# Mixture-of-experts products with weights stationary, tokens streamed, and routing weights applied on rows

### What is the reference?

```python
h = _layernorm(x) * (1 + cb) + sb
logits = h @ router_w.T                      # 32 experts
probs = softmax(logits)
rw, sel = top_k(probs, 8)
rw = rw / sum(rw)
for e in range(32):                          # w_gate, w_up: 256x96, w_down: 96x256
    w_e = sum(where(sel == e, rw, 0))
    acc += (silu(h @ w_gate[e]) * (h @ w_up[e])) @ w_down[e] * w_e[:, None]
x = x + gb * acc
```

### What does the change do?

Gate and up are computed with the weights as the stationary operand and the tokens streamed, so the hidden rows lie on partitions and the product goes into the down matmul without a transpose. A block is now 128 hidden rows (32 rows of each of four experts, by a new order of the weights on the host) with all 256 tokens; the first group's three blocks are run per tile of 128 tokens, so there are 6 narrow and 21 full blocks. The routing weights, which now differ along columns, are repeated over 128 columns for each group and transposed into PSUM, and multiplied in by VectorE. TensorE runs the first eight blocks before it needs a routing weight, and the held blocks are caught up two or three at a time. Both tiles' outputs share a PSUM bank, GpSimd waits for the second tile's normed tokens before it goes on with the weights of group 2, and ScalarE's splits are placed one to a block from block 5 on.

```diff
-HV = 3
-UNFUSED = 2
+IE = P // GE
+SUBS = [(0, b, t * P, (t + 1) * P) for t in range(QT) for b in range(GK)]
+SUBS += [(g, b, 0, Q) for g in range(1, GROUPS) for b in range(GK)]
+NS = len(SUBS)
+FIRST = QT * GK
+HELD = FIRST + 2
+SR, MR, HR = 2, 8, 4
+SPREAD_TURNS = {FIRST + GK * (g - 1): g for g in range(3, GROUPS)}
+SPREAD_TURNS.update({HELD - 1: 0, HELD + 1: 1, HELD + 3: 2})
+READY = {s: [s] for s in range(HELD + 3, NS)}
+READY.update({HELD - 1: [0, 1, 2], HELD: [3, 4, 5], HELD + 1: [6, 7], HELD + 2: [8, 9, 10]})
+DOWN = {s: [s - 2] for s in range(HELD + 4, NS + 2)}
+DOWN.update({HELD: [0, 1, 2], HELD + 1: [3, 4, 5], HELD + 2: [6, 7], HELD + 3: [8, 9]})
...
+TURN_FIRST = 5
...
-            def gate_up(s, k, between=None):
...
-                    last = mm3(PS[:, bank, 0:GI], h2_hi[:, c, tok], h2_lo[:, c, tok],
-                               gu_hi[g % ERING][:, c, k, :], gu_lo[g % ERING][:, c, k, :], c == 0, c == C - 1)
...
+            def gate_up(s):
+                g, b, lo, hi = SUBS[s]
+                pe.wait_ge(wlo_gu, C * (g + 1))
+                pe.wait_ge(h2lo_done, 1 if hi <= P else QT)
+                reach(pe, sil_done, s - 1)
+                rows = slice(b * P, (b + 1) * P)
+                for k in range(2):
+                    if k == 1:
+                        reach(pe, um_done, s - 1)
+                    dst = up_slot(s) if k else PS[:, BK_GATE[s % 2], 0:width(s)]
+                    for c in range(C):
+                        last = mm3(dst, gu_hi[g % ERING][:, c, k, rows], gu_lo[g % ERING][:, c, k, rows],
+                                   h2_hi[:, c, lo:hi], h2_lo[:, c, lo:hi], c == 0, c == C - 1)
+                    last.then_inc(u_done if k else g_done, 1)
+
+            def spread_weights(g):
+
+                pe.wait_ge(weighed, g + 1)
+                reach(pe, hv_done, first_sub(g))
+                for t in range(QT):
+                    last = nc.tensor.transpose(Wp[:, t * P:(t + 1) * P], w_rows[:, g % 2, t, :], id_f[:, :])
+                last.then_inc(spread, 1)
 
             def down(s):
-                g, t = divmod(s, QT)
+                g, b, lo, hi = SUBS[s]
                 pe.wait_ge(hvlo_done, s + 1)
                 pe.wait_ge(wlo_d, g + 1)
-                for k in range(GK):
-                    rows = slice(k * P, (k + 1) * P)
-                    last = mm3(PS[:, BK_OUT[t], 0:M], hvT_hi[:, s % 2, rows], hvT_lo[:, s % 2, rows],
-                               d_hi[g % ERING][:, k, :], d_lo[g % ERING][:, k, :], g == 0 and k == 0,
-                               g == GROUPS - 1 and k == GK - 1)
+                for t in range(lo // P, hi // P):
+                    tok = slice(t * P - lo, (t + 1) * P - lo)
+                    last = mm3(Op[:, t, :], hv_hi[:, s % HR, tok], hv_lo[:, s % HR, tok], d_hi[g % ERING][:, b, :],
+                               d_lo[g % ERING][:, b, :], s == 0, s == NS - 1, shared=True)
                 last.then_inc(down_done, 1)
...
-            gate_up(0, 0, between=lambda: turn_h2(1))
-            gate_up(0, 1)
-            route(1)
-            for s in range(1, STEPS + 3):
...
+            for s in range(NS):
+                if s == 1:
+                    turn_h2(1)
+                if s == GK:
+                    route(1)
+                gate_up(s)
+                if s in SPREAD_TURNS:
+                    spread_weights(SPREAD_TURNS[s])
+                for i in DOWN.get(s, []):
+                    down(i)
+            for s in range(NS, NS + 2):
+                for i in DOWN[s]:
+                    down(i)
...
+            def weigh(s):
+                g, _, lo, hi = SUBS[s]
+                dve.wait_ge(um_done, s + 1)
+                dve.wait_ge(spread, g + 1)
+                reach(dve, hvlo_done, s - 1)
+                nc.vector.tensor_tensor(hv_slot(s), um[:, s % MR, 0:hi - lo], Wp[:, lo:hi],
                                         ALU.mult).then_inc(hv_done, 1)
...
+            def finish(t):
+                dve.wait_ge(down_done, NS)
+                settle(nc.vector.tensor_tensor(y_gated[:, t, :], Op[:, t, :], gate[:, 1, :], ALU.mult))
+                nc.vector.tensor_tensor(out_sb[:, t, :], y_gated[:, t, :], x1[:, t, :], ALU.add).then_inc(out_ready, 1)
+
+            def spread_rows(g):
+                reach(dve, spread, g - 1)
+                w = picked[:, :, g * GE:(g + 1) * GE].unsqueeze(3).to_broadcast([P, QT, GE, IE])
+                nc.vector.tensor_tensor(w_rows[:, g % 2].rearrange("p t (e i) -> p t e i", i=IE), w,
+                                        winv[:, :].unsqueeze(2).unsqueeze(3).to_broadcast([P, QT, GE, IE]),
+                                        ALU.mult).then_inc(weighed, 1)
...
+            for s in range(GK + 1, NS):
+                times_up(s)
+                ready = READY.get(s, [])
+                for n, i in enumerate(ready):
+                    if n > 1:
+                        hv_low(ready[n - 2])
+                    weigh(i)
+                for i in ready[-2:]:
+                    hv_low(i)
+                if s + 1 >= first_sub(2) and s + 1 < NS and SUBS[s + 1][1] == 0:
+                    spread_rows(SUBS[s + 1][0])
...
+            pool.wait_ge(h2lo_done, QT)
             for turn in NORM_TURNS + STEP_TURNS:
                 low_expert(*turn)
```

More of the change, by code:

```diff
@@ L29 @@
 GROUPS = E // GE
-STEPS = GROUPS * QT
+IE = P // GE
 EPS = 1e-5
@@ L57 @@
 BK_ROWS = 0
-BK_GATE, BK_UP, BK_TURN = [0, 1], [2, 3], [4, 5]
+BK_GATE, BK_UP, BK_HV, BK_SPREAD = [0, 1], [2, 3], [5, 7], 4
 BK_H2 = [[0, 1], [4, 5]]
-BK_LOGIT = 6
-BK_OUT = [7, 6]
+BK_LOGIT = BK_OUT = 6
 def build(nc, x, xo, c_rows, wcols, wrows, rwT, rope, ident, maskf, wqk, wv, wo, wgu, wd, out):
@@ L95, in build @@
         rest = sb("rest", [P, QT, E])
-        picked = sb("picked", [P, QT, E])
         wsum = sb("wsum", [P, QT])
         winv = sb("winv", [P, QT])
-        w_tok = sb("w_tok", [P, QT, E])
         raw_gu = sb("raw_gu", [P, 2, C, 2, GI])
@@ L157, in build @@
         d_lo += [sb(f"d_lo{j}", [P, GK, M], F32R) for j in range(2, ERING)]
[L159 to L162, removed]
+        sil = sb("sil", [P, SR, Q])
+        um = sb("um", [P, MR, Q])
+        w_rows = sb("w_rows", [P, 2, QT, P])
+        hv_hi = sb("hv_hi", [P, HR, Q], F32R)
+        hv_lo = sb("hv_lo", [P, HR, Q], F32R)
         out_sb = sb("out_sb", [P, QT, M])
@@ L173, in build @@
         PS = ctx.enter_context(nc.psum_tensor("PS", [P, 8, T], F32))
+        picked = PS[:, BK_HV[0], Q:Q + QT * E].rearrange("p (t e) -> p t e", e=E)
         def attended(m):
@@ L260, in build @@
         sil_done = sem("sil_done")
+        um_done = sem("um_done")
+        weighed = sem("weighed")
+        spread = sem("spread")
         hv_done = sem("hv_done")
-        hv_weighed = sem("hv_weighed")
-        hv_turned = sem("hv_turned")
         hvhi_done = sem("hvhi_done")
@@ L281, in place, with first_sub, width, up_slot @@
             return QT * m + tiles(m).index(t) + 1 if m >= 0 else 0
+        def first_sub(g):
+            return FIRST + GK * (g - 1) if g > 0 else 0
+        def width(s):
+            return SUBS[s][3] - SUBS[s][2]
+        def up_slot(s):
+            return PS[:, BK_UP[s % 2], 0:width(s)]
+        def hv_slot(s):
+            return PS[:, BK_HV[s % 2], 0:width(s)]
+        Op = PS[:, BK_OUT, :].rearrange("p (t m) -> p t m", t=QT)
+        Wp = PS[:, BK_SPREAD, 0:Q]
         def own(ap):
@@ L553, in route @@
                 last.then_inc(logits_done, 1)
-            def gate_up(s, k, between=None):
-                g, t = divmod(s, QT)
[L557 to L565, removed]
-                    last = mm3(PS[:, bank, 0:GI], h2_hi[:, c, tok], h2_lo[:, c, tok],
-                               gu_hi[g % ERING][:, c, k, :], gu_lo[g % ERING][:, c, k, :], c == 0, c == C - 1)
-                    if c == 0 and between is not None:
-                        between()
-                last.then_inc(u_done if k else g_done, 1)
@@ L572, in turn_hv @@
[L572 to L577, removed]
-                for k in range(GK):
-                    last = nc.tensor.transpose(PS[:, BK_TURN[s % 2], k * P:(k + 1) * P],
-                                               hv[:, s % HV, k * P:(k + 1) * P], id_f[:, :])
-                last.then_inc(hv_turned, 1)
+            def gate_up(s):
[12 more added lines that the diff above has]
+                    last.then_inc(u_done if k else g_done, 1)
@@ L639, in split_gu @@
                     act.wait_ge(qk_done, H)
-                reach(act, u_done, QT * (g - ERING + 1))
+                reach(act, u_done, first_sub(g - ERING + 1) if g >= ERING else 0)
                 copy(gu_hi[g % ERING][:, c], raw_gu[:, g % 2, c]).then_inc(whi_gu, 1)
@@ L644, in split_d @@
                 act.wait_ge(ld_d[g % 2], 16 * (g // 2 + 1))
-                reach(act, down_done, QT * (g - ERING + 1))
+                reach(act, down_done, first_sub(g - ERING + 1) if g >= ERING else 0)
```

(57 more changed lines are left out.)

### What did one profiled run look like?

One profiled execution on the slowest core, in us unless ns is written; L12 is line 12 of the kernel. 1 busy time (PEld: TensorE's weight loads), 2 busy tenths in 40 slices (PEclk: granted clock), 3 DMA queues, 4 the chain that ended last, 5 costly groups with the idle time before them and its releaser, 6 DMA issues.

```text
span 211.1 us, 3661 instructions; the slowest of 8 cores (209.1 to 211.1 us)
## 1 busy us (share of the span) xinstructions
PE 195.7 (93%) x1196; PEld 170.8 (81%) x1196; DVE 146.1 (69%) x329; ACT 139.7 (66%) x303; POOL 125.6 (60%) x76
## 2 busy tenths in 40 slices
PE   7399999898999998999999999988989999999993
PEld 2247778786988896998888989873979999999993
DVE  1876899769976699678679769578395525252654
ACT  2481587985798997878778878778237565564230
POOL 0083738875889998995779970006037977886000
PEclk9859999999999999999999999999699999999999
DMA  5999930999103006009200000000610651620001
GB/s 145 279 268 335 316 146 5 240 284 260 59 0 99 3 9 192 0 12 318 74 3 0 2 0 3 0 3 0 183 42 0 227 221 62 243 75 0 0 3 50
DMA packets 6498, 21.96 MB, mean 104 GB/s; under 512 B 848, under 2 KB 1360, under 8 KB 6480
## 3 DMA queue, kind: packets, MB, share of 16 engines
q1 hardware_dynamic: 6480, 21.73, 33.9%
HBM read 21.46 MB, written 0.26 MB: 103 GB/s over the span
## 4 chain that ended last, share of the span: by engine, by line
PE 65%; DVE 15%; issue 6%; ACT 5%; POOL 4%; DMA 3%; SPq 1%; DVEq 0%; ACTq 0%; POOLq 0%
PE PS L378 17%; PE PS L380 16%; PE PS L379 16%; PE PS L455 5%; PE PS L385 3%; DMA id_f<-ident 3%; PE PS L441 3%; DVE sinx L908 3%; DVE sinx L909 3%; PE PS L579 3%; POOL rot_f L1153 2%; ACT prob L682 2%; POOL rot_lo L1126 2%; DVE o_lo L891 1%; DVE PS L916 1%
## 5 line engine op out<-in xcount | busy, mean ns | idle before, releaser
L1126 POOL TENSOR_TENSOR gu_lo<-raw_gu,gu_hi 128x768 fp32r<-128x768 f32 x16 | 30.0, 1888 | 23.7 <-ACT gu_hi L616 23.7
L1126 POOL TENSOR_TENSOR rot_lo<-rot_f,rot_hi 128x768 fp32r<-128x768 f32 x14 | 25.8, 1843 | 16.7 <-ACT rot_hi L616 16.7
L1153 POOL TENSOR_TENSOR rot_f<-cosx,sinx 128x768 f32<-128x768 f32 x14 | 28.9, 2062 | 3.8 <-DVE sinx L909 3.7
L1092 DVE SCALAR_TENSOR_TENSOR hv<-PS,w_tok,sil 128x96 f32<-128x96 f32 x56 | 13.9, 311 | 23.7 <-PE PS L380 23.7
L682 ACT ACTIVATE prob<-PS,negmax 128x512 f32<-128x512 f32 (+1 forms) x32 | 18.4, 578 | 14.4 <-DVE negmax L916 14.4
L905 DVE TENSOR_TENSOR cosx<-PS,rope_sb 128x768 f32<-128x768 f32 x16 | 15.3, 957 | 15.9 <-PE PS L380 15.9
L1126 POOL TENSOR_TENSOR qk_lo<-raw_qk,qk_hi 128x512 fp32r<-128x512 f32 x16 | 21.7, 1360 | 4.1 <-ACT qk_hi L616 4.0
L378 PE MATMUL PS<-gu_hi,h_hi 128*128 128x384 f32 x64 | 22.4, 350 | 0.1
L455 PE MATMUL PS<-probT,vals 128*128 128x256 f32 (+3 forms) x120 | 20.2, 311 | 2.5 <-ACT prob L682 2.5
L378 PE MATMUL PS<-h_hi,qk_hi 128*128 128x512 f32 (+1 forms) x64 | 21.8, 341 | 0.4 <-DVE sinx L909 0.2
L379 PE MATMUL PS<-gu_lo,h_hi 128*128 128x384 f32 x64 | 22.2, 347 | 0.0
(11 more groups left out here) (124 smaller groups left out, 564.6 us busy)
## 6 DMA issues: line engine op xcount, KB each, us to landing
raw_gu<-wgu SPq DMA_DIRECT2D x8, 768.0 KB, 6.0
raw_qk<-wqk SPq DMA_DIRECT2D x8, 512.0 KB, 5.5
raw_d<-wd SPq DMA_DIRECT2D x8, 384.0 KB, 6.1
raw_v<-wv SPq DMA_DIRECT2D x4, 512.0 KB, 9.9
raw_o<-wo SPq DMA_DIRECT2D x4, 512.0 KB, 11.5
wcols_sb<-wcols SPq DMA_DIRECT2D x2, 512.0 KB, 8.8
rope_sb<-rope SPq DMA_DIRECT2D x1, 768.0 KB, 12.5
xn<-x SPq DMA_DIRECT2D x2, 256.0 KB, 4.3
```

Of the source, the lines that this page charges most:

```text
L1126: return nc.gpsimd.tensor_tensor(dst, src, hi.bitcast(F32), ALU.subtract)
L1153: nc.gpsimd.tensor_tensor(rot_f[:, :], cosx[:, :], sinx[:, :], ALU.add).then_inc(rotated, 1)
```

### What were the times without the change?

| what | value |
| --- | --- |
| time, median of 3 runs | 212.98 us (212.5 to 214.58) |
| profiled execution, its own time | 212.87 us |
| profiled execution, span of the slowest core | 211.1 us |
| TensorE busy | 195.7 us (93%) |
| VectorE, ScalarE, GpSimd busy | 146.1, 139.7, 125.6 us |
| last VectorE operation, 128x256, starts 208.46 | 0.42 us |
| span of the cores | 209.1 to 211.1 us |
| mean granted TensorE clock of the cores | 0.973 to 0.992 |

### Did it help?

New time over old: 1.0186, so slower.

| | before | after |
| --- | --- | --- |
| time, median of 4 runs each | 212.74 us (211.75 to 214.58) | 216.94 us (216.13 to 217.59) |
| ratio after / before | | 1.0186, 95% interval 1.0107 to 1.0264 |
| profiled execution, its own time | 212.87 us | 216.95 us |
| its span, slowest core | 211.1 us | 215.2 us |
| median span of cores 0 to 3, and 4 to 7 | 210.5, 210.2 us | 213.2, 213.3 us |

What follows compares the result with a forecast made beforehand. TensorE was taken to bound the kernel from the normed tokens (about 146.5 us) on. Its work stayed 56.0 us; -2.0 of waits, +1.5 at the end and about 0.5 of catching up net 0.0: 213.0 us, range 208.6 to 221.5.

Steps and rivals of the forecast that it cites:

- TensorE's own work level: From normed tokens ready to the end: matmuls and transposes sum to 56.0 us before and after, nothing gained.
- the transposes: In the expert stage: 48 old transposes go, 16 for the token weights come, about 0.25 us a pair, 2.0 us.
- the narrow matmuls: First group's gate and up: 72 matmuls of 128 columns at 0.105 us each, 7.6 us; called the doubtful term.
- the full ones: Gate and up of 21 full blocks: 12 matmuls of 256 columns take 1.41 us a block, 29.6 us in all.
- the down products: Down matmuls of all groups: six at the same pace take 0.70 us, 24 x 0.70 = 16.8 us.
- The pace of narrow matmuls, taken from weight loads and not from columns: First group: 0.105 us per 128-column matmul, as for 128x128 four-byte weight loads, instead of 0.059 us by columns.
- The rival by which these matmuls fall to the pace of plain fp32: First group: 0.228 us per 128-column matmul, 8.9 us more, 221.9 us; slower by over 1% in all had 0.35.
- The two old waits go, -2.0 us: TensorE's waits of 0.97 us for the second tile's norm and 1.01 us for routing go, work lying behind both.
- VectorE, ScalarE and GpSimd have work for under 90% of a block's time and stay behind: In the blocks: these three engines are busy under 90% of a block's time, so TensorE remains the bound.
- Catching up stalls TensorE about 0.5 us: After the routing weights arrive: catching up on eleven held blocks stalls TensorE about 0.5 us.
- The end, +1.5 us: After the last matmuls: four vector or scalar operations instead of two, about 0.7 us uncovered, and two more of 0.42 us.

### Why was the prediction right in range and wrong in its sum?

The forecast was 213.0 us, no change, in a range of 208.6 to 221.5; the kernel took 216.94 us against 212.74 before (ratio 1.0186, interval 1.0107 to 1.0264). TensorE's own matmul work stayed level; the main cause is waits of TensorE for VectorE that the new order of the work brings. Moving two of VectorE's and TensorE's pieces one block earlier, with a third move that gave nothing, took the kernel to 213.54 us against 212.49 before (ratio 1.0045, interval 1.0017 to 1.0072), and the expert stage from 62.8 to 60.2 us, where the kernel before has 59.6 us.

- **TensorE's own work level: nearly right.** The forecast was 56.0 us on both sides. By the starts on core 1, gate and up went from 33.8 to 37.9 us (72 narrow ones at 0.111 us are 8.0, 21 blocks of 1.42 are 29.9), down from about 18.2 to 17.7, the transposes from 16 x 0.25 = 4.0 to 8 x 0.14 = 1.1: together 0.6 to 0.7 us more. That the sum came so near is in part luck: the forecast terms were 0.4 us short for the narrow matmuls, 0.3 for the full ones and 0.9 for the down products, and 0.9 us too long for the transposes.
- **The pace of narrow matmuls, taken from weight loads and not from columns: right.** 0.105 us was forecast, 0.111 us measured. In a place where TensorE is back to back, 36 matmuls of 256 columns issued as 72 of 128 made the stage 3.7 us longer. The Trainium skill, "TensorE: Matmul & The Clock Gate", section "Back-to-back issue gap", says that in a stream of loads and matmuls the spacing is set by both, and gives about 81 ns at 128 columns; the trace agrees that the spacing is set by more than the columns, but for float32r it is 111 ns here. The rival by which these matmuls fall to the pace of plain fp32, 0.228 us, did not come.
- **The narrow width isn't what separates 216.9 from 213.0.** The forecast had 7.6 us for these matmuls and they took 8.0. Part of them runs beside the routing chain, the small VectorE operations from the logits to the routing weights. With half of these 72 matmuls left out, the kernel took 217.78 us, no less: TensorE then waited 2.7 us instead of 0.67 for a product held behind the chain, and its clock fell to half. With the two pieces one block earlier and these products moved ahead in the chain as well, the stage was 60.8 to 61.2 us, no shorter than with all 72. There too the clock fell to half; what the narrow blocks would cost without that isn't shown (about 1.6 us by an estimate from one core).
- **The two old waits go, -2.0 us: right in size, and not only for the reason given.** Neither 0.97 us for the second tile's norm nor 1.01 us for the routing is left. The forecast said that work lies behind both. But the norm also took VectorE 1.72 us before and 0.41 us after, as GpSimd now waits until the tokens are ready, and an operation of the routing chain took 1.35 us before, beside a GpSimd subtraction, and 0.21 us after.
- **"VectorE, ScalarE and GpSimd have work for under 90% of a block's time and stay behind": this is the step that failed.** The busy share was right (on core 1, from 175 to 210, VectorE has 2.7 to 4.0 us in each 5 us, ScalarE at most 3.7, GpSimd at most 4.4), and says nothing on order. Behind a block's matmuls come a product with up, one with the weights, ScalarE's high part, a low part, and only then the rows for the next group: in group 4 they ended at 179.73, and TensorE was ready for their transposes at 179.51 and started at 179.79. That is 0.27 to 0.30 us in each of five groups; with the rows written one block earlier the stage was 1.1 us shorter.
- **"Catching up stalls TensorE about 0.5 us": the term that was far too small.** It was 1.8 us on core 1 by the starts: 0.4 among the first three blocks' down products, 1.15 us where group 2's weights are transposed, and 0.27 us in the down products behind that. The larger part is not backlog: VectorE stood 2.31 us for transposes that TensorE had put behind the next block. With them issued one block earlier the stage was 1.4 us shorter.
- **Waits of 0.67 us in block 5 and 0.2 us ahead of block 2 were not foreseen,** by the starts 0.8 and 0.2 us. The first is for a product with up that stands behind most of the routing chain. Moved forward, it left 0.38 us one block later, and no gain.
- **The end, +1.5 us: about right in kind.** By the starts the last down products are 0.70 us late instead of 0.25, and four VectorE operations follow instead of two, 2.0 us instead of 1.2 from the last matmul's start: about 1.2 us together. The order of the end was not tried.

With the measured terms, all by the starts: 212.7 + 0.6 of matmuls, - 2.3 of old waits, + 1.4 of late rows, + 1.8 of catching up, + 0.8 + 0.2 of the unforeseen waits, + 1.2 at the end give 216.4 us, against 216.94. The rest is open; falls of the clock, which differ from core to core and run to run and cost a core that has one about 1.5 us, are of that size.

### What carries over to other kernels?

An engine that is about 60% busy can still hold the bound engine once in each period: walk one period in order, with the durations of the rows, and ask for each piece when it is needed and what its engine does first. What is needed next group and not next block belongs early in the block. When TensorE's order holds a small operation that another engine waits for, look at both directions of the wait, since the stall shows later and under another name. Before cutting work that runs beside a latency chain, ask what would run there instead.

### What did the runs show of the hardware?

- A float32r matmul of 128 columns with its own 128x128 weight load starts 0.111 us after the last, one of 256 columns 0.119 us, one of 384 0.176 us. The Trainium skill, "TensorE: Matmul & The Clock Gate", section "Weight-path perf modes — Fast Weight Load (FWL) and DoubleRow", says that the fast weight load is off for FP32 inputs. The trace fits that, without showing the cause: a 128x128 load for float32r lasts 0.189 us in the kernel after (core 1), the bf16 one of the warm-up matmuls 0.114 us. Those have 512 columns, so no run compares the spacing of narrow ones.
- A VectorE operation with two SBUF inputs and 64 elements a partition took 0.22 us alone, and 1.13 us (core 1, kernel after, 151.17 to 152.30) beside a GpSimd subtraction, ending with it (148.61 + 3.60 = 152.21). It took 1.68 us in the kernel with half of the narrow matmuls left out and three more products with up moved ahead in the chain. The Trainium skill, "SBUF — State Buffer", section "Who interferes with whom", says that a VectorE instruction with two SBUF inputs contends with a GpSimd one that reads SBUF, for a shared pair of ports under an exclusive lock. The trace agrees: in these rows VectorE's operation ends with GpSimd's. The difference of the same size written to PSUM, with both inputs in SBUF, took 0.21 us in the kernel after, where GpSimd was idle, and 1.71 us beside a GpSimd operation in that kernel with half of the narrow matmuls left out, so the place of the output doesn't help.
- With those matmuls left out, TensorE stood for 1.97 us (core 2). The granted clock fell to 0.50 within that wait and stayed there until about 159.3, through 5 us of back-to-back matmuls; 256-column matmuls started 0.214 us apart instead of 0.119. On core 1 it fell behind a wait of 0.72 us and stayed at 0.50 for about 10 us. After the waits of 0.67 us in the kernel after it fell on one core of eight, and after those of 0.97 us in the kernel before on three.
